# Values of the local stage projected by parity of the head, and their key blocks assembled by ten transfers a tile

## The chip, the cores and the metric

The kernel runs on one core of a Trainium2 chip. The metric is the device time of one launch in microseconds (us). Before the change it is 2748.99 us, the median of three runs between 2748.05 and 2751.7. The engines are named as in the profile: PE is TensorE, DVE VectorE, ACT ScalarE, POOL GpSimd, and SP (SyncE) issues most of the transfers.

## The reference

One sequence of 2048 tokens with 128 channels goes through a causal attention over all tokens (16 heads of 8), and then through six layers of attention in windows, each with a feed-forward part. Everything is in f32. Cut to what matters (constant set-up, masks and the rotary tables are left out, words stand for some expressions):

```python
def shift_tokens(t):                      # half of the channels from the token before
    a, s = jnp.split(t, 2, -1)
    s = jnp.pad(s, ((0, 0), (1, 0), (0, 0)))[:, :-1]
    return jnp.concatenate([a, s], -1)

def local_attention(q, k, v):             # windows of w = 32 tokens, 16 heads of 64
    bq, bk, bv = (y.reshape(b, h, n // 32, 32, d) for y in (q, k, v))
    look = lambda y: concatenate([previous window of y, own window of y], axis=3)
    bk2, bv2 = look(bk), look(bv)         # 64 keys for each window of 32 queries
    sim = jnp.einsum('bhwie,bhwje->bhwij', bq, bk2) * 8.0
    attn = softmax(where(mask, -max, sim), -1)
    return jnp.einsum('bhwij,bhwje->bhwie', attn, bv2)

def attn_layer(x, Wqkv, qs, ksc, Wo):
    q, k, v = heads of x @ Wqkv           # 128 -> 3 x 1024
    q, k = l2norm(q) * qs, l2norm(k) * ksc
    q, k = rotary embedding of both, with a scale that grows for q and falls for k
    return local_attention(q, k, v) @ Wo  # 1024 -> 128

def ffn_layer(x, g, bln, W1, b1, W2, b2):
    a, gate = jnp.split(layernorm(x) @ W1 + b1, 2, -1)
    return a * gelu(gate) @ W2 + b2

x = x + layernorm(attention(layernorm(x), Wq, bq, Wk, bk, Wv, bv, Wo, bo))
y = layernorm(x)
for i in range(6):
    y = attn_layer(shift_tokens(y), ...) + y
    y = ffn_layer(shift_tokens(y), ...) + y
return x + layernorm(y)
```

For this change the line to look at is the last einsum: each window of 32 queries reads the values of 64 keys, those of the window before and its own.

## The kernel before

The first stage is the full attention. It ends near 849 us in the profiled execution, and the change does not touch it. What follows is called the local stage here.

*Tiles and iterations.* The local stage has six layers of 16 tiles, 128 tokens (four windows) a tile: 96 tiles, `NTILE`. They are software-pipelined. Iteration n does the projections of tile n (lag 0), scores and softmax of tile n-1 (lag 1), the product with the values, the output projection and the layer norm of tile n-2 (lag 2), and the feed-forward part of tile n-3 (lag 3). Each engine has its own program; `it(n, t, l)` writes one iteration, and the order inside it is written out by hand. `flat` strings the iterations together: the first 16 are unrolled, the next five layers are a loop on the engine with a body of 16 iterations, and four iterations drain. So ACT, DVE, POOL and PE come back to the loop's head four times. SP's program is unrolled all the way (L548).

*The values before.* `value_projection` (L949) takes 64 keys of a tile at once (`m` is 0 for the first 64, 1 for the rest). It has two matmuls (L954): the even heads' values go to partitions 0 to 63 of a bank, the odd heads' to 64 to 127, so each has 64 output columns on the array. ACT's `values` (L703) copies the bank to `vv`, block 2m+1. `vv` has two halves (tiles alternate) of four key blocks, one for each window: 32 keys of the window before, 32 of its own, for both parities of the head on partitions 0 to 63 and 64 to 127. The projections fill blocks 1 and 3 as they stand. Blocks 2 and 0 are put together by copies from SBUF to SBUF that SP issues: `copied` (L526) makes four after the first half's copy and two after the second's, and `passed` (L537) carries the last window's keys on to the other half, for the next tile, in two. All eight are 32 partitions by 512 values, 64 KB.

*Where the projections stand.* In iteration n, PE projects the first half of tile n behind four q transposes (L945), and the second half of tile n-1 right after the PV block. The PV block (L987 to L999) has one small matmul (L992) for the waits and 64 pairs (L997), each a 32-query by 64-key block of one head.

*What orders the rest.* In one iteration ACT copies q from the bank (L694), POOL multiplies by the sine table (L617) and squares (L623), DVE sums the squares (L1267), adds the rotated part (L1274), later scales (L1280), takes the maxima (L1328) and subtracts them (L1331), and ACT takes the exponential (L755). PE's transposes (L945) and ACT's copies of them (L719) lie in between, and ACT's square for the layer norm (L766) releases PE's last matmul of an iteration (L1096). Weights of the next layer are issued by SP at the layers' ends (L402 is `wv`, L391 and L394 `wqk`), each once its last reader has gone by; they stand in SP's one queue of instructions between the copies.

*Clearing.* Ahead of the local stage DVE clears `kT` (L1239) and `vv` (L1240, 4096 values a partition).

## Time and profile before

| | us |
|---|---|
| timed, median of three (lowest, highest) | 2748.99 (2748.05, 2751.7) |
| the profiled execution, its own time | 2754.7 |
| its span in the trace | 2752.8 |
| PE busy, matmuls | 2351.4 (85%) |
| DVE busy | 2027.6 (74%) |
| ACT busy | 1707.2 (62%) |
| POOL busy | 911.8 (33%) |

The profile is of one execution; its time is 5.7 us over the median of the timed runs. Instructions are grouped by their line in the kernel. Where an engine stood idle before an instruction, the view names what ended the idle time: another engine's instruction, a transfer, or "issue", which means that it waited for nothing that the profile shows. PE's matmuls and its weight loads (PEld) are listed apart, and in f32 a matmul has two records of each. Waits on semaphores, branches and register instructions are in none of the views, though they are in the program.

### The profile page before, as it was taken

To read this page: it belongs to the slowest core of one execution; us is meant where nothing else is said; L and a number is where in the kernel's file an instruction comes from. 1 tells how busy PE (TensorE), PEld (TensorE's weight loads), DVE (VectorE), ACT (ScalarE), POOL (GpSimd) and SP (SyncE) were. 2 spreads that over 40 slices of the span, in tenths; PEclk is the share of its full clock that TensorE was granted. 3 is DMA by queue.
4 is the path that set the end of the run, shared out by engine and by line. 5 is a ranking of instruction groups with operands and counts; after the bars stand their busy time and mean duration, and the time that the engine had idled before them with its cause. 6 is when DMAs were issued, how large, how long until landed. Compare 5 with 4: busy or idle time off the path is not lost. (4 is left out here: it accounts for less than half of the span.)

```text
span 2752.8 us, 95843 instructions
## 1 busy us (share of the span) xinstructions
PE 2351.4 (85%) x36648; PEld 1451.3 (53%) x36648; DVE 2027.6 (74%) x2560; ACT 1707.2 (62%) x3577; POOL 911.8 (33%) x502
## 2 busy tenths in 40 slices
PE   2469868778873999999999999999998999999994
PEld 1113212122221667766766667666676667667674
DVE  5576636346216888888888888888888888888884
ACT  1005534434662777777776777677776777777773
POOL 4100000000002455454454544445444454444440
PEclk7559989899996999999999999999999999999996
DMA  3410020200000111211112111111112111211110
GB/s 101 60 38 1 10 29 1 28 11 1 3 1 8 33 30 31 53 48 29 31 38 57 35 31 30 51 47 30 29 41 58 32 29 30 53 45 34 30 30 24
DMA packets 63130, 89.59 MB, mean 33 GB/s; under 512 B 20050, under 2 KB 31072, under 8 KB 62640
## 3 DMA queue, kind: packets, MB, share of 16 engines
q1 hardware_dynamic: 62062, 81.89, 13.2%
q8 instruction: 313, 5.13, 0.8%
q0 software_dynamic: 608, 1.37, 0.2%
q14 instruction: 147, 1.20, 0.1%
HBM read 28.48 MB, written 4.39 MB: 12 GB/s over the span
## 5 line engine op out<-in xcount | busy, mean ns | idle before, releaser
L617 POOL TENSOR_TENSOR arena<-arena 128x1024 f32<-128x1024 f32 x192 | 466.8, 2431 | 1076.6 <-ACT arena L694 1076.6
L668 ACT ACTIVATE arena<-bank 128x512 f32<-128x512 f32 (+3 forms) x640 | 311.1, 551 | 455.4 <-PE bank L857 272.5
L1167 DVE TENSOR_REDUCE arena<-bank 128x1 f32<-128x1024 f32 (+7 forms) x384 | 339.6, 910 | 204.7 <-PE bank L836 140.8
L945 PEld LDWEIGHTS bank<-ident,arena 128*128 128x128 f32 x3072 | 341.5, 143 | 185.6 <-issue 115.2
L945 PE MATMUL bank<-ident,arena 128*128 128x128 f32 x3072 | 424.4, 281 | 13.1 <-DVE arena L1280 8.2
L719 ACT ACTIVATE arena<-bank 128x512 f32<-128x512 f32 x768 | 419.3, 604 | 25.0 <-PE bank L945 21.1
L939 PE MATMUL bank<-wqk,arena 128*128 128x512 f32 x768 | 390.3, 632 | 35.8 <-issue 22.0
L634 POOL TENSOR_TENSOR arena<-arena 128x1024 f32<-128x1024 f32 x96 | 182.4, 1900 | 631.2 <-ACT arena L694 631.2
L694 ACT ACTIVATE arena<-bank 128x1024 f32<-128x1024 f32 x192 | 196.4, 1023 | 311.0 <-PE bank L939 308.2
L1267 DVE TENSOR_REDUCE arena<-arena 128x16 f32<-128x1024 f32 x192 | 233.4, 1216 | 145.4 <-POOL arena L623 138.9
L833 PE MATMUL bank<-arena 128*128 (+4 forms) x640 | 212.4, 396 | 133.1 <-DMA arena<-in_c_zeros 86.6
L853 PE MATMUL bank<-arena 128*128 (+4 forms) x640 | 209.6, 372 | 47.7 <-ACT arena L668 18.2
L1260 DVE TENSOR_TENSOR arena<-bank,arena 128x1024 f32<-128x1024 f32 x192 | 234.2, 1220 | 14.7 <-ACT arena L694 11.8
L1280 DVE TENSOR_TENSOR arena<-arena 128x1024 f32<-128x1024 f32 x192 | 233.4, 1216 | 7.7 <-ACT arena L714 7.3
L1274 DVE TENSOR_TENSOR arena<-arena 128x1024 f32<-128x1024 f32 x192 | 234.2, 1220 | 1.4 <-POOL arena L617 1.2
L833 PEld LDWEIGHTS bank<-arena 128*128 128x128 bf16 (+1 forms) x640 | 52.6, 100 | 318.0 <-issue 213.5
L954 PE MATMUL bank<-wv,arena 128*64 128x512 f32 x768 | 210.6, 624 | 0.8 <-issue 0.7
L939 PEld LDWEIGHTS bank<-wqk,arena 128*128 128x128 f32 x768 | 133.9, 194 | 145.6 <-issue 118.6
L960 PE MATMUL bank<-arena,wo 128*128 128x128 f32 x1536 | 203.4, 276 | 0.4 <-ACT arena L719 0.4
L960 PEld LDWEIGHTS bank<-arena,wo 128*128 128x128 f32 x1536 | 187.4, 192 | 0.6 <-issue 0.6
L623 POOL TENSOR_TENSOR arena<-arena 128x1024 f32<-128x1024 f32 x96 | 182.2, 1898 | 0.0
L997 PE MATMUL bank<-arena 64*32 64x64 f32 x12288 | 150.3, 228 | 27.5 <-issue 27.5
(148 smaller groups left out, 3544.8 us busy)
## 6 DMA issues: line engine op xcount, KB each, us to landing
arena<-arena SPq DMA_DIRECT2D x768, 64.0 KB, 2.0
arena<-qk_parts SPq DMA_DIRECT2D x72, 128.0 KB
wqk<-in_L_ffn_Wqkv SPq DMA_DIRECT2D x12, 512.0 KB, 3.7
qk_parts<-arena SPq DMA_DIRECT2D x6, 512.0 KB, 2.6
wv<-in_L_ffn_Wqkv SPq DMA_DIRECT2D x6, 512.0 KB, 4.3
wo<-in_L_ffn_Wo SPq DMA_DIRECT2D x6, 512.0 KB, 4.0
w<-in_L_ffn_W SPq DMA_DIRECT2D x6, 341.0 KB, 3.0
out<-x SPq DMA_DIRECT2D x1, 1024.0 KB, 5.1
```

Of the source, the lines that this page charges most:

```text
L617: gp.tensor_tensor(rots[:, s], raw_qk[:, s], tab(l, t, s, 1).to_broadcast([P, H, DH]), ALU.mult).then_inc(done, 1)
L668: act.activation(ring[:, u % 8, lo:QC], bank[:, 4 + u % 3, lo:QC], ACT.Exp, scale=SCALE1).then_inc(exp_done, 1)
L719: act.activation(dst, bank[:, src + b, :].rearrange("p (k t) -> p k t", k=4), ACT.Copy).then_inc(done, 1)
L833: last = mm(bank[:, b, 0:n], qst[:, bass.ds(slot, 1), h, P * t:P * t + P], kst[:, bass.ds(slot, 1), h, j:j + n], start=True, stop=True)
L939: return mm(bank[:, 2 * s + b, :], resid[:, own], wqk[:, 1024 * s + 512 * b:1024 * s + 512 * b + 512], start=True, stop=True)
L945: last = pe.transpose(bank[:, out + b, P * (i % 4):P * (i % 4) + P], src[:, i].rearrange("p h d -> p (h d)"), ident[:, :])
L960: last = mm(bank[:, 2, 0:P], wo[:, i, :], attT[:, i, :], start=i == 0, stop=i == 7, skip_group_check=True)
L1167: ve.tensor_reduce(pmax[:, h * NT + t, c:c + 1], src, AX.X, ALU.max).then_inc(piece_read, 1)
L1260: ve.tensor_tensor(qkr[:, s], bank[:, 2 * s:2 * s + 2, :].rearrange("p b (h d) -> p (b h) d", d=DH), tab(l, t, s, 0).to_broadcast([P, H, D ...
L1267: ve.tensor_reduce(ss[:, s], sq, AX.X, ALU.add).then_inc(done, 1)
L1274: ve.tensor_tensor(halves(qkr[:, s]), halves(qkr[:, s]), halves(rots[:, s])[:, :, ::-1, :], ALU.add).then_inc(done, 1)
L1280: ve.tensor_tensor(qkr[:, s], qkr[:, s], rn[:, s].unsqueeze(2).to_broadcast([P, H, DH]), ALU.mult).then_inc(done, 1)
```

## The change

The values are projected for all 128 keys of a tile at once, and the two projections of a tile now divide the heads: `m` is 0 for the even heads and 1 for the odd ones. Each is one matmul with 128 output columns. ACT copies the bank to a new tile `vn` (two halves by tile, two parities, keys on their own partitions). PE reads from `vn` those key blocks that lie on the right partitions there (window 1 for the even heads, window 3 for the odd). The others are assembled in `vv`, which has three blocks now and no second half, by ten transfers: two that carry the last window of the tile before (`v_passed`), and eight from the tile's own values (`v_copied`), two of which are twice as large. All ten are issued together, behind the second value copy; so the copies that stood at the end of SP's iteration are gone from there. The waits on `v_copied` and `v_passed` follow: PE asks for the carried blocks of its own tile now, and ACT for those of the tile before. DVE clears `vn` (2048 values a partition) in place of `vv`.

```diff
--- before.py
+++ after.py
@@ -239,7 +239,8 @@
         part(2)
         qT = part(8, P)
         kT = part(2, 8, W + P)
-        vv = part(2, WPT, 8, DH)
+        vn = part(2, 2, 8, DH)
+        vv = part(3, 8, DH)
         prob = part(8, 2, 2 * W)
         probT = part(8, P)
         att = part(8, 2, DH)
@@ -523,23 +524,22 @@
                 stack(g + 1, (g + 1) % 2)
             maxima(NHG - 1, (NHG - 1) % 2)
 
-            def copied(n, m):
-
-                par = n % 2
-                wait(sp, v_read, 2 * n + m + 1)
+            def copied(k):
+
+                sp.wait_ge(v_read, 2 * k + 2)
+                wait(sp, pv_ready, k)
+                wait(sp, v_passed, 32 * k)
+                wait(sp, v_copied, 128 * k)
+                own, last = vn[:, k % 2], vn[:, 1 - k % 2]
                 for odd in range(2):
                     r = DH * odd
-                    sp.dma_start(vv[r:r + W, par, 2 * m], vv[r:r + W, par, 2 * m + 1]).then_inc(v_copied, 16)
-                    if m == 0:
-                        sp.dma_start(vv[r + W:r + 2 * W, par, 2], vv[r + W:r + 2 * W, par, 1]).then_inc(v_copied, 16)
-
-            def passed(n):
-
-                wait(sp, pv_ready, n)
-                wait(sp, v_passed, 32 * n)
+                    sp.dma_start(vv[r + W:r + 2 * W, 0], last[3 * W:4 * W, odd]).then_inc(v_passed, 16)
                 for odd in range(2):
-                    r = DH * odd + W
-                    sp.dma_start(vv[r:r + W, 1 - n % 2, 0], vv[r:r + W, n % 2, 3]).then_inc(v_passed, 16)
+                    r = DH * odd
+                    sp.dma_start(vv[r:r + W, 0], own[0:W, odd]).then_inc(v_copied, 16)
+                    sp.dma_start(vv[r:r + W, 1], own[2 * W:3 * W, odd]).then_inc(v_copied, 16)
+                    sp.dma_start(vv[r + W:r + 2 * W, 1], own[W:2 * W, odd]).then_inc(v_copied, 16)
+                    sp.dma_start(vv[r:r + DH, 2], own[DH - r:2 * DH - r, odd]).then_inc(v_copied, 16)
 
             def ends_layer(m):
 
@@ -550,11 +550,10 @@
                     sp.wait_ge(q_proj, n + 1)
                     weights_q(sp, n // NT + 1)
                 if 1 <= n <= NTILE:
-                    copied(n - 1, 1)
+                    copied(n - 1)
                     if ends_layer(n - 1):
                         sp.wait_ge(v_proj, 2 * n)
                         weights_v(sp, (n - 1) // NT + 1)
-                    passed(n - 1)
                 if ends_layer(n - 2):
                     sp.wait_ge(wo_ready, n - 1)
                     weights_o(sp, (n - 2) // NT + 1)
@@ -567,9 +566,6 @@
                 if ends_layer(n - 3):
                     sp.wait_ge(w2_ready, n - 2)
                     weights_2(sp, (n - 3) // NT + 1)
-                if n < NTILE:
-                    wait(sp, v_copied, 96 * n)
-                    copied(n, 0)
             sp.wait_ge(all_done, 1)
             sp.dma_start(out.rearrange("b (t p) c -> p (b t) c", p=P), x[:, :, :]).then_inc(out_done, 16)
             sp.wait_ge(out_done, 16)
@@ -698,9 +694,9 @@
 
                     act.wait_ge(v_proj, 2 * k + m + 1)
                     wait(act, pv_ready, k - 1)
-                    wait(act, v_copied, 96 * (k - 1))
-                    wait(act, v_passed, 32 * (k - 1))
-                    act.activation(vv[:, (t + m) % 2, 2 * m + 1], bank[:, 7, :].rearrange("p (k d) -> p k d", k=8),
+                    wait(act, v_copied, 128 * (k - 1))
+                    wait(act, v_passed, 32 * k)
+                    act.activation(vn[:, (t + m) % 2, m], bank[:, 7, :].rearrange("p (k d) -> p k d", k=8),
                                    ACT.Copy).then_inc(v_read, 1)
 
                 def inverse_norm(s, summed, normed, floor, ln, done):
@@ -948,10 +944,8 @@
 
                 def value_projection(tv, m):
 
-                    wv2 = wv[:, :].rearrange("p (k h d) -> p k h d", h=2, d=DH)
-                    keys = resid[:, P * tv + 2 * W * m:P * tv + 2 * W * m + 2 * W]
-                    for odd in range(2):
-                        last = mm(bank[DH * odd:DH * odd + DH, 7, :], keys, wv2[:, :, odd, :], start=True, stop=True)
+                    heads = wv[:, :].rearrange("p (k h d) -> p k h d", h=2, d=DH)[:, :, m, :]
+                    last = mm(bank[:, 7, :], resid[:, P * tv:P * tv + P], heads, start=True, stop=True)
                     last.then_inc(v_proj, 1)
 
                 def project_output(half):
@@ -987,15 +981,21 @@
                 if on(n, 2):
 
                     pe.wait_ge(pT_read, 2 * (n - 1))
-                    pe.wait_ge(v_copied, 96 * (n - 1))
-                    wait(pe, v_passed, 32 * (n - 2))
+                    pe.wait_ge(v_copied, 128 * (n - 1))
+                    pe.wait_ge(v_passed, 32 * (n - 1))
                     mm(bank[:, 4, 0:1], ident[:, :], mean[:, :], start=True, stop=True)
                     for i in range(8):
                         for j in range(WPT):
                             for odd in range(2):
                                 r = DH * odd
+                                if j % 2 == 0:
+                                    keys = vv[r:r + DH, j // 2, i, :]
+                                elif j // 2 == odd:
+                                    keys = vn[r:r + DH, t % 2, odd, i, :]
+                                else:
+                                    keys = vv[r:r + DH, 2, i, :]
                                 last = mm(bank[W * j:W * j + W, 4 + odd, DH * i:DH * i + DH], probT[r:r + DH, i, W * j:W * j + W],
-                                          vv[r:r + DH, t % 2, j, i, :], start=True, stop=True)
+                                          keys, start=True, stop=True)
                     last.then_inc(pv_ready, 1)
                 if on(n, 1):
 
@@ -1237,7 +1237,7 @@
             ve.wait_ge(x_norm, NT)
             ve.wait_ge(table_ready, 6 * PHASES)
             step(ve.memset(kT, 0.0))
-            step(ve.memset(vv, 0.0))
+            step(ve.memset(vn, 0.0))
             step(ve.memset(mid[:, 0:1], 0.0))
             step(ve.memset(eps, EPS))
             step(ve.memset(tiny, 1e-24))
```

SP's program at the end of the first layer, before: four copies of the layer's last tile (L532, L534), two more behind its second value copy (L532), the issue of the next layer's `wv` (L402), and the two carried blocks (L542). All the tiles' names lie in one `arena`.

```order
L532 DMA arena<-arena 32x512 [waits v_read,v_copied]
L534 DMA arena<-arena 32x512
L532 DMA arena<-arena 32x512
L534 DMA arena<-arena 32x512
L532 DMA arena<-arena 32x512 [waits v_read]
L532 DMA arena<-arena 32x512
L402 DMA wv<-in_L_ffn_Wqkv 128x1024 [waits v_proj]
L542 DMA arena<-arena 32x512 [waits v_passed,pv_ready]
L542 DMA arena<-arena 32x512
```

The same place after the change: one block of ten, and `wv` (now L403) behind it.

```order
L536 DMA arena<-arena 32x512 [waits v_passed,v_copied,pv_ready,v_read]
L536 DMA arena<-arena 32x512
L539 DMA arena<-arena 32x512
L540 DMA arena<-arena 32x512
L541 DMA arena<-arena 32x512
L542 DMA arena<-arena 64x512
L539 DMA arena<-arena 32x512
L540 DMA arena<-arena 32x512
L541 DMA arena<-arena 32x512
L542 DMA arena<-arena 64x512
L403 DMA wv<-in_L_ffn_Wqkv 128x1024 [waits v_proj]
```

Moved: `wv` stood behind two copies of the last tile and ahead of its two carried blocks; now it stands behind all ten.

PE in a later iteration, at the projection behind the q transposes, before (L428 are waits; `wv`, `arena`, `ident` and `bank` are the weights, the values' source, the identity and the PSUM tile):

```order
L1072 ISA
L428 ISA [waits wv_loaded]
L428 ISA [waits v_read]
L954 MATMUL bank<-wv,arena 64x512 [waits gelu_ready]
L954 MATMUL bank<-wv,arena 64x512
L945 MATMUL bank<-ident,arena 128x128 x4
```

The same place after the change:

```order
L1072 ISA
L429 ISA [waits wv_loaded]
L429 ISA [waits v_read]
L948 MATMUL bank<-wv,arena 128x512 [waits gelu_ready]
L941 MATMUL bank<-ident,arena 128x128 x4
```

One instruction of the program is gone in each projection, two records of matmul and two of weight load as the trace counts them; the waits stay. In the PV block the number of matmuls is the same.

## Rows read from the trace of the kernel before

**Rows 1.** The page's busy shares: engine, busy us, share of span, instructions.

```profile
PE 2351.4 (85%) x36648; PEld 1451.3 (53%) x36648; DVE 2027.6 (74%) x2560; ACT 1707.2 (62%) x3577; POOL 911.8 (33%) x502
```

**Rows 2.** Timeline, one regular tile: start, length, engine, line, operation, [idle before <-releaser].

```profile
1903.26 1.02 ACT L694 ACTIVATE arena<-bank 128x1024 f32<-128x1024 f32 x1
...
1906.60 1.18 SPq L532 DMA_DIRECT2D arena<-arena  x2
...
1908.92 1.22 DVE L1267 TENSOR_REDUCE arena<-arena 128x16 f32<-128x1024 f32 x1 [1.75 <-POOL arena L623]
...
1916.37 1.06 ACT L755 ACTIVATE arena<-arena 128x1024 f32<-128x1024 f32 x1 [0.87 <-DVE arena L1331]
...
1917.81 0.59 ACT L703 ACTIVATE arena<-bank 128x512 f32<-128x512 f32 x1
...
1921.54 1.05 PE L997 MATMUL bank<-arena 64*32 64x64 f32 x83
...
1921.59 1.03 ACT L694 ACTIVATE arena<-bank 128x1024 f32<-128x1024 f32 x1
```

**Rows 3.** Timeline, the same tile, TensorE between the k projection and the q transposes.

```profile
1912.30 1.98 PE L939 MATMUL bank<-wqk,arena 128*128 128x512 f32 x4
...
1914.12 0.83 PE L1066 MATMUL bank<-arena,w 128*128 128x128 f32 x6
...
1914.79 0.60 PE L945 MATMUL bank<-ident,arena 128*128 128x128 f32 x4
...
1915.32 1.08 PE L954 MATMUL bank<-wv,arena 128*64 128x512 f32 x4
...
1916.33 0.66 PE L945 MATMUL bank<-ident,arena 128*128 128x128 f32 x4
```

**Rows 4.** List of waits, TensorE: engine, line <- what ended it: us, times, longest.

```profile
PE bank L1096 <- ACT arena L766: 16.7, 62, 0.5
...
PE bank L997 <- issue: 27.5, 24, 2.1
...
PE bank L939 <- issue: 22.0, 9, 4.3
```

**Rows 5.** Timeline and windows, TensorE: a stop in L997, and a regular tile's transposes.

```profile
1654.23 0.32 PE L997 MATMUL bank<-arena 64*32 64x64 f32 x9 [1.83 <-issue]
...
1655.51 3.59 PE L945 MATMUL bank<-ident,arena 128*128 128x128 f32 x16
...
1656.00:1660.00 4.00, 4.00 (x25) 4.00 (x24) 3.44 (x4) 2.66 (x5) 1.20 (x2) 0.62 0.22 53
...
1905.44 1.97 PE L945 MATMUL bank<-ident,arena 128*128 128x128 f32 x16
```

**Rows 6.** Timeline at the loop's second return, and the page's instruction queue.

```profile
1766.61 3.78 PE L939 MATMUL bank<-wqk,arena 128*128 128x512 f32 x4 [3.86 <-issue]
...
1770.58 1.02 ACT L694 ACTIVATE arena<-bank 128x1024 f32<-128x1024 f32 x1 [5.51 <-PE bank L939]
...
q8 instruction: 313, 5.13, 0.8%
```

**Rows 7.** Transfers: page's issue list, SP and PE timelines, landing times of L402.

```profile
arena<-arena SPq DMA_DIRECT2D x768, 64.0 KB, 2.0
...
1774.50 1.19 SPq L532 DMA_DIRECT2D arena<-arena  x2
...
1775.74 0.58 SPq L402 DMA_DIRECT2D wv<-in_L_ffn_Wqkv  x1
...
DMA to landing us min/median/max: 4.1/4.3/5.4
...
1784.79 1.08 PE L954 MATMUL bank<-wv,arena 128*64 128x512 f32 x4
```

**Rows 8.** Timeline before the local stage: the clearing of `vv`, and ACT behind it.

```profile
852.49 3.47 DVE L1240 MEMSET arena<- 128x4096 f32 x1 [0.92 <-DVE arena L1239]
...
856.62 0.59 ACT L683 ACTIVATE arena<-bank 64x512 f32<-64x512 f32 x1 [11.38 <-DVE arena L1245]
```

## The prediction

> **What bounds the kernel now.** I read the page's busy shares first. PE is busy for 85% of the span and more than any other engine [rows 1], and nearly without a gap in the local stage, so a change that shortens PE's work looks like a gain. The timeline of one tile says otherwise. Follow ACT's copy of the q projection (L694) to the next tile's: 1903.26, then POOL's two products (L617, L623), DVE's sum (L1267), which waited 1.75 for POOL, on through DVE to the maximum (L1328), the difference (L1331), ACT's exponential (L755), which waited 0.87 for it, ACT's value copy (L703) and squares, and L694 again at 1921.59 [rows 2]. That loop takes 18.33 us, each link begins where the one before ends, and PE is not in it: PE itself waits on it: the list of waits has PE at L1096 behind ACT 62 times, 16.7 us in all, 0.27 each [rows 4]. So in a regular tile PE has room, and what it saves is waited away.
>
> PE is in front only where it was stopped for instructions ("issue": no semaphore was late). The waits name two such places: L997, 24 times and 27.5 us in all, and L939, 9 times and 22.0 us [rows 4]. In one of the first, PE stood still for 1.83 ahead of the last 9 of the block's 128 records, and then did 16 transposes in 3.59 where a regular tile needs 1.97; the granted clock of that stretch was 0.62, so mostly the lower of the two levels. Both together make that tile some 3.2 longer (1.83 + 1.62, less the room of 0.27) [rows 5]. The largest of the second kind is the return of the loop over layers: PE stood for 3.86, and ACT's L694 waited 5.51 for it [rows 6].
>
> **The change part by part**, against the profiled execution's own 2754.7 us (span 2752.8), which is 5.7 above the median of the three timed runs, 2748.99.
>
> *The projection.* Two matmuls of 64 columns side by side become one of 128, twice a tile. Before, L954 has its four records and the next weight load starts 1.01 after its start. A full-width f32 matmul of 512 columns (L939) takes 1.82 for two, 0.91 each [rows 3]. So 0.10 is saved where L954 follows other small work. Behind the four q transposes it is a little more: from the first of them at 1914.79 to the next ones at 1916.33 are 1.54; four of the sixteen that took 1.97 [rows 5] are 0.49, which leaves 1.05 against 0.91. So 0.24 a tile, 23 us over 96 tiles if PE were the bound. It is not: regular tiles give 0. PE is late in some five tiles a layer (the stops and the tiles after a return), so in five layers 25 x 0.24 = 6, of which I take 5. Term: -5, bounds -23 and 0.
>
> The Trainium skill, "TensorE: Matmul & The Clock Gate", Part 3, has column tiles run at once, with a span of one matmul and some 4 ns a tile. By that the pair cost no more than one full matmul, and this term would be 0 and the sum 5 higher. The trace here differs by the 0.10 above.
>
> *Values and DVE.* ACT's two copies keep their shape. The cleared tile is half as large; the 3.47 of L1240 stand on the way to L683, which waited for DVE [rows 8]. Term: -1.7, bounds -3.5 and 0.
>
> *The transfers.* Before, eight of 64 KB a tile in two groups; now ten (two of 128 KB) in one, all behind the second value copy. SP starts one each 0.6 (1.19 for two), and one lands 2.0 after its issue [rows 7]. From the second copy's end at 1774.50 the last would land at 10 x 0.63 + 2.0 = 8.3 later. The reader is the next tile's L997, 14.9 after such a copy's end (1906.60 to 1921.54) [rows 2]: slack near 6. The first two free the other half of `vn` after 3.3; ACT writes it 11 later (L703 at 1917.81). Queued behind the waiting SP are only weights. One of them gets late: `wv` for the next layer was issued 1.24 after the copy, behind two transfers; now it is behind ten, at +6.3, and with 4.3 to land it arrives at +10.6, near 1785.1. L954 used it at 1784.79 [rows 7]. Late by 0.3 there, up to 1.4 with the slowest landing (5.4), in five layers; L1096 has 0.27 of room. Term: +1.5, bounds 0 and +7.
>
> *PE's instruction stream.* Each projection has four records less (two loads, two matmuls), so eight a tile. The instruction queue brought 313 packets in 5.13 MB [rows 6], 16.4 KB each. I counted the trace's records one by one, register and wait operations included (the views leave those out): the stops of L997 come at the same count in every layer, and the counts differ by multiples of 256, in the unrolled first layer too. So a packet is 256 records, and PE stops when the packet runs out inside the 256 fast records of L997. The first packet edge comes 138 records behind the loop's return. Ahead of that return stand 31 projections, 124 records less, and one more wait (`v_passed` in the third tile): 123 less. The edge moves to 138 + 123 = 261, that is 256 + 5: after the return PE finds five instructions in the packet it has just fetched, and must then wait for the next. A packet fetched with nothing in hand costs 3.86 [rows 6]; the next one is asked for when the first is entered, so I take 3.0 (bounds 0, if both are fetched together, and 3.86). There are four returns: term +12, bounds 0 and +15.4. Nothing hides it, since ACT waits for PE there.
>
> The edges inside the tiles move as well. Before, a layer has two bad ones in L997. By the same count it then has four: at record 238 of the block in the layer's first tile, 212 in the sixth, 232 in the twelfth, and one right behind the block in the seventh. A bad edge costs up to 3.2 [rows 5]; without the slow clock 1.6; one further forward in the block costs less. I take 1.0 a layer more, five layers: +5. If all vanished it would be -25 (two of 2.5, between 1.6 and 3.2, in five layers), if they doubled at full price +25.
>
> The Trainium skill, "Runtime: NRT & Kernel Launch", section "Instruction fetch mechanics", has blocks of 16 KiB, 256 instructions, a fetch forced by a branch that leaves the window, and calls a crossing "mostly hidden". The first two agree with the count. By the last this term of 5 would be 0 and the sum 5 lower; the 27.5 us above speak against it.
>
> **Sum:** -5 -1.7 +1.5 +12 +5 = +11.8, or 2766.5 on the profiled execution; less 5.7 for the timed runs, 2761.
>
> **Rivals.**
> 1. *Nothing to see.* The return's second packet comes in time and the edges are a wash: -5 -1.7 +1.5 gives 2744 to 2749. For it: the loop without PE [rows 2], which is also my base. Against it: PE had 128 records more in hand after the return than it will have.
> 2. *The edges turn out well* (faster). Place: L997. The transfers of the first value copy, which now lie ahead of L997 (the last issue about 1 us before it), are gone, and with them whatever delays PE's fetch there. If each stop shrinks below PE's room, two a layer at 1.6 to 3.2 go, -16 to -32, against +12 at the returns and the 5.2 above: near 2737. It decides if stops in L997 fall below about 0.5. For it: the stops in L997 differ, up to 2.1 and 1.15 in the mean. Against: four edges for two.
> 3. *PE bounds after all* (faster). All of the 0.24 a tile is kept: 2749 - 23 = 2726. For it: the 85%. Against: 62 waits of PE for ACT.
> 4. *The transfers are late in each tile* (slower). If ten in a row go at 1.3 or more each, as single issues do, the last lands after 15, against 14: 1 us x 96, some 2845. Against: most issues take 0.6.
>
> **How the numbers follow.** Forecast 56%, rival 1 21%, rival 2 18%, rival 3 3%, rival 4 2%. A difference of 0.2%, 5.5 us, is about what the runs can tell apart. The forecast is slower by more than that in nearly all its cases (2755 to 2780); rival 1 is the same; rivals 2 and 3 are faster. So slower 0.57, same 0.21, faster 0.22. The forecast's own range is 2752 to 2778; with rivals 1 and 2 let in as far as 8 in 10 asks, 2739 to 2780.
>
> **What would show it.** A regular tile still 18.3 from L694 to L694, with PE's wait at L1096 longer by some 0.2. Behind each return two stops of PE, the second near 3 us after at most a weight load or two of L939. Stops in L997 in the layer's 1st, 6th and 12th tile, none in the 4th and 11th. `wv` landing at or just after the first L954 of the new layer. Wrong, if L694 to L694 shrinks in regular tiles (then PE was the bound), if PE waits for `v_copied` at L992, or if the first L939 behind the return runs through.

## The result

The changed kernel takes 2761.52 us, the median of 20 runs (2750.59 to 2770.13); the kernel before, in 20 runs beside them, 2751.77 (2745.88 to 2761.28). The ratio is 1.0031, 95% interval 1.0020 to 1.0042: slower by about 0.3%. Forecast was 2761 in 2739 to 2780. The time fits, but in part by luck: two terms of the sum were far off, with opposite signs.

The profiled execution has a span of 2761.0 us against 2752.8. Its difference can be laid out along the program from the starts of the first q copy of each tile (L694 before, L690 after):

| us | before | after | difference |
|---|---|---|---|
| up to the first q copy | 865.5 | 860.9 | -4.6 |
| first layer, 16 tiles | 291.2 | 288.8 | -2.4 |
| first tile of the other five layers | 96.0 | 115.4 | +19.4 |
| second to fifteenth tile of those | 1319.4 | 1308.6 | -10.8 |
| last tile of four layers (loop's return) | 95.6 | 103.1 | +7.5 |
| the rest | 85.2 | 84.2 | -0.9 |

Two lines of the page follow. PE's busy time is 36 us less than in [rows 1]; about half of that is matmuls of the first stage that this trace lacks (x36112 against x36648, where the change takes away 384). The instruction queue is unchanged from [rows 6] but for one packet:

```profile
PE 2315.3 (84%) x36112; PEld 1493.0 (54%) x36264; DVE 2027.0 (73%) x2560; ACT 1704.5 (62%) x3577; POOL 904.1 (33%) x502
...
q8 instruction: 312, 5.11, 0.8%
```

The boundary of two layers is where the time went. The timeline at the loop's first return and in the tile behind it (start, length, engine, line, operation, idle before):

```profile
1456.42 1.21 PE L935 MATMUL bank<-wqk,arena 128*128 128x512 f32 x1 [3.56 <-issue]
...
1459.35 2.72 PE L935 MATMUL bank<-wqk,arena 128*128 128x512 f32 x3 [1.71 <-issue]
...
1462.26 1.02 ACT L690 ACTIVATE arena<-bank 128x1024 f32<-128x1024 f32 x1 [7.08 <-PE bank L935]
...
1466.16 1.19 SPq L536 DMA_DIRECT2D arena<-arena  x2
...
1474.85 0.58 SPq L403 DMA_DIRECT2D wv<-in_L_ffn_Wqkv  x1
...
1478.90 1.44 PE L948 MATMUL bank<-wv,arena 128*128 128x512 f32 x2 [3.82 <-DMA wv<-in_L_ffn_Wqkv]
...
1480.64 0.60 ACT L699 ACTIVATE arena<-bank 128x512 f32<-128x512 f32 x1 [3.75 <-PE bank L948]
...
1486.04 1.03 ACT L690 ACTIVATE arena<-bank 128x1024 f32<-128x1024 f32 x1
```

PE stops twice, 3.56 and, one matmul record later, 1.71, where it stopped once in [rows 6]; ACT's q copy waits 7.08 against 5.51. Then the second thing: SP begins the ten transfers at 1466.16 and reaches `wv` (now L403) only at 1474.85, 8.7 later. PE is idle from 1475.08 and waits 3.82 for the weights, ACT's value copy waits 3.75 for PE. In [rows 7] `wv` was issued 1.24 after the first transfer.

PE also comes for `wv` earlier than before: 8.9 to 9.0 behind the end of the second value copy in all five layers, where the kernel before has 9.8 to 10.5. There PE was stopped on the way, in the first tile of each layer; at the place of [rows 7]:

```profile
1781.77 1.98 PE L939 MATMUL bank<-wqk,arena 128*128 128x512 f32 x4 [1.35 <-issue]
```

Of the nine stops of L939 in [rows 4] four are the returns, 16.1 in all, and five are this one, 0.9 to 1.5 each. Counted in the trace's records it lies whole steps of 256 from the stops in L997, so it is an edge of a packet too, and the change moved it away.

The wait for `wv` is not the whole price. Behind it the granted clock is 0.50 to 0.62 in four of the five layers, so mostly the lower of its two levels (1.2 and 2.4 GHz), and 1.00 in the last. The windows of the third and the sixth layer (columns: PE, PEld, DVE, ACT, POOL busy, granted clock, DMA share, GB/s):

```profile
1478.90:1483.00 4.10, 4.09 (x16) 3.29 (x17) 2.12 (x3) 1.53 (x4) 0.67 (x1) 0.58 0.00 0
2409.50:2413.50 4.00, 4.00 (x21) 2.86 (x22) 3.16 (x4) 2.27 (x8) 1.71 (x1) 1.00 0.00 0
```

The first tile takes 22.5 to 25.5 in the four, 20.9 in the last.

The list of waits of PE (us in all, times, longest), which answers to [rows 4]:

```profile
PE bank L935 <- issue: 24.0, 11, 4.0
...
PE bank L997 <- issue: 21.0, 19, 1.6
...
PE bank L948 <- DMA wv<-in_L_ffn_Wqkv: 14.6, 5, 3.8
...
PE bank L948 <- issue: 5.8, 5, 1.3
...
PE bank L1096 <- ACT arena L762: 18.4, 66, 0.5
...
PE bank L1082 <- DVE arena L1338: 19.0, 46, 2.6
```

Five layers pay 14.6 for `wv`. The stops in L997 are fewer and shorter, 21.0 against 27.5; a new one stands behind the block, ahead of L948, in each layer's seventh tile, 5.8 in five. The last line, in the kernel before, was

```profile
PE bank L1082 <- DVE arena L1338: 6.3, 17, 2.4
```

That is where PE's shorter projection went: into waits for DVE (L1082, 19.0 against 6.3) and for ACT (18.4 against 16.7). A regular tile shows it, q copy to q copy and the projection behind the q transposes:

```profile
1908.72 1.03 ACT L690 ACTIVATE arena<-bank 128x1024 f32<-128x1024 f32 x1
...
1920.72 1.02 PE L948 MATMUL bank<-wv,arena 128*128 128x512 f32 x2
...
1921.58 0.60 PE L941 MATMUL bank<-ident,arena 128*128 128x128 f32 x4
...
1927.15 1.02 ACT L690 ACTIVATE arena<-bank 128x1024 f32<-128x1024 f32 x1
```

From L690 to L690 it is 18.43 here. Of the 70 tiles that are neither first nor last of the five layers, 34 take 18.30 to 18.40, as many as in the kernel before [rows 2]. The projection runs for 0.86 up to the next transposes, against 1.01 in [rows 3]. PE is faster and the tile is not. That the waits come from the projection, experiment 2 shows.

A stop in L997, in the twelfth tile of the second layer, and the window behind it (columns as above):

```profile
1361.36 1.38 PE L997 MATMUL bank<-arena 64*32 64x64 f32 x117
...
1364.11 0.33 PE L997 MATMUL bank<-arena 64*32 64x64 f32 x11 [1.36 <-issue]
...
1364.50:1367.50 3.00, 3.00 (x22) 2.48 (x23) 2.71 (x3) 1.69 (x4) 2.51 (x2) 1.00 0.00 0
```

Against [rows 5] the stop is 1.36 instead of 1.83 and the granted clock behind it is 1.00, the higher level, instead of 0.62. The eleventh tiles of 21.6 to 21.8 (three of five before) are gone, and the longest tile inside a layer is 19.9. That is one execution: in experiment 1, with the same instructions on PE, one twelfth tile takes 21.6, and the granted clock behind its stop is 0.50.

The clearing answers to [rows 8]:

```profile
849.60 1.76 DVE L1240 MEMSET arena<- 128x2048 f32 x1 [0.49 <-DVE arena L1239]
...
852.01 0.59 ACT L679 ACTIVATE arena<-bank 64x512 f32<-64x512 f32 x1 [9.24 <-DVE arena L1245]
```

1.76 instead of 3.47, and ACT starts on it as before.

### The profile page after: what moved, and what is told of

It is laid out like the page before. It is cut to its first block and busy times, and to the rows that moved or that the text cites. A ratio compares the mean times of both kernels' runs of the same rounds, so it can differ in the third digit from the quotient of the medians.

```text
span 2761.0 us, 95117 instructions
## 1 busy us (share of the span) xinstructions
PE 2315.3 (84%) x36112; PEld 1493.0 (54%) x36264; DVE 2027.0 (73%) x2560; ACT 1704.5 (62%) x3577; POOL 904.1 (33%) x502
## 5 line engine op out<-in xcount | busy, mean ns | idle before, releaser
L941 PEld LDWEIGHTS bank<-ident,arena 128*128 128x128 f32 x3072 | 357.6, 143 | 138.5 <-issue 103.8
L941 PE MATMUL bank<-ident,arena 128*128 128x128 f32 x3072 | 414.8, 278 | 11.6 <-DVE arena L1280 8.9
L690 ACT ACTIVATE arena<-bank 128x1024 f32<-128x1024 f32 x192 | 196.5, 1024 | 324.5 <-PE bank L935 320.2
L829 PE MATMUL bank<-arena 128*128 (+4 forms) x609 | 202.3, 396 | 144.1 <-DMA arena<-in_c_zeros 92.0
L849 PE MATMUL bank<-arena 128*128 (+4 forms) x615 | 202.1, 371 | 33.4 <-ACT arena L664 20.4
L948 PE MATMUL bank<-wv,arena 128*128 128x512 f32 x384 | 212.2, 633 | 20.3 <-DMA wv<-in_L_ffn_Wqkv 14.6
L829 PEld LDWEIGHTS bank<-arena 128*128 128x128 bf16 (+1 forms) x640 | 52.6, 100 | 322.7 <-issue 218.1
L849 PEld LDWEIGHTS bank<-arena 128*128 128x128 bf16 (+1 forms) x640 | 59.3, 98 | 200.7 <-issue 101.7
```

Of the source, the lines that this page charges most:

```text
L829: last = mm(bank[:, b, 0:n], qst[:, bass.ds(slot, 1), h, P * t:P * t + P], kst[:, bass.ds(slot, 1), h, j:j + n], start=True, stop=True)
L849: last = mm(bank[:, b, lo:QC], kst[:, bass.ds(slot, 1), h, P * kt:P * kt + P], qst[:, bass.ds(slot, 1), h, QC * qc + lo:QC * qc + QC], sta ...
L941: last = pe.transpose(bank[:, out + b, P * (i % 4):P * (i % 4) + P], src[:, i].rearrange("p h d -> p (h d)"), ident[:, :])
```

## The experiments

All are compared with the kernel before, run beside them on the same chip; ratios with 95% intervals. "Tile" means the time from one tile's first q copy to the next one's, averaged over the five layers behind the first.

**1. `wv` first.** SP issues the next layer's `wv` ahead of the ten transfers.

```diff
-                    copied(n - 1)
                     if ends_layer(n - 1):
                         sp.wait_ge(v_proj, 2 * n)
                         weights_v(sp, (n - 1) // NT + 1)
+                    copied(n - 1)
```

> The changed kernel, with SP issuing the next layer's wv ahead of the ten transfers of the layer's last tile instead of behind them. Theory A (the queue on SP made wv late): the profile of the changed kernel has PE waiting 14.6 us in five places for wv, and the layer's first tile takes 25.5, 23.8, 22.5, 22.7, 20.9 from L690 to L690. Those waits go to about 0, the first tiles come to 19 to 20.5, and the time falls by 10 to 17 us, from 2761 to 2744-2751. Rival B (the first tile is long because PE came out of the loop's return late, and wv only lies in front of what is late anyway): the wait for wv goes, the tile stays within 1 us, the time falls by less than 4 us.

Measured: 2747.09, ratio 0.9994 (0.9978 to 1.0011). The same place of its timeline:

```profile
1451.37 1.21 PE L935 MATMUL bank<-wqk,arena 128*128 128x512 f32 x1 [3.68 <-issue]
...
1454.57 2.72 PE L935 MATMUL bank<-wqk,arena 128*128 128x512 f32 x3 [1.98 <-issue]
...
1457.47 1.02 ACT L690 ACTIVATE arena<-bank 128x1024 f32<-128x1024 f32 x1 [7.48 <-PE bank L935]
...
1461.13 0.33 SPq L403 DMA_DIRECT2D wv<-in_L_ffn_Wqkv  x1
...
1470.81 1.02 PE L948 MATMUL bank<-wv,arena 128*128 128x512 f32 x2
...
1476.71 1.02 ACT L690 ACTIVATE arena<-bank 128x1024 f32<-128x1024 f32 x1
```

Both stops of the return are still there (3.68, 1.98), so rival B had its chance: but `wv` goes out at 1461.13, L948 waits for nothing, and the first tile takes 19.05 in the mean instead of 23.08. The last tile stays at 25.5. So in the profiled executions the late `wv` costs 4.0 a layer, 20 us in five. By the timed runs it is some 10 us (the ratios 1.0031 and 0.9994; 5 to 16 if both intervals are allowed for). Rival B falls.

**2. Two halves.** The projection is cut by keys, so that PE has the records of the kernel before, with all else changed.

```diff
-                    last = mm(bank[:, 7, :], resid[:, P * tv:P * tv + P], heads, start=True, stop=True)
+                    for half in range(2):
+                        keys = resid[:, P * tv + DH * half:P * tv + DH * half + DH]
+                        last = mm(bank[DH * half:DH * half + DH, 7, :], keys, heads, start=True, stop=True)
```

> The changed kernel, with each value projection cut into two matmuls of 64 keys, so that PE has its eight records a tile back, and everything else (ten transfers, vn, wv behind them) stays. Theory A (places of PE's stops follow from the count of records alone): the stops return to record 233 of L997 in the layer's fourth tile and 238 in its eleventh, as in the kernel before; behind the loop's return PE stops once (3.6 to 3.9) and not twice; the waits for wv stay near 14 us. Returns -7, tiles inside a layer about +8 to +11: 2759 to 2768. Rival (the stops belong to the transfers that now lie elsewhere): stops stay in the sixth and twelfth tile, two at each return, and the time is 2761 plus up to 23 for the dearer projection.

Measured: 2753.64, ratio 1.0015 (1.0001 to 1.0028), below the range. The places are as theory A has them: stops at records 233 and 238 of the fourth and eleventh tile, and one stop at the return:

```profile
1461.22 3.43 PE L935 MATMUL bank<-wqk,arena 128*128 128x512 f32 x4 [3.51 <-issue]
...
1479.47 1.08 PE L950 MATMUL bank<-wv,arena 128*64 128x512 f32 x4 [1.68 <-DMA wv<-in_L_ffn_Wqkv]
```

The sizes were wrong. The wait for `wv` is 8.1 in all (1.68 here), not 14: it goes out 6.9 to 7.4 behind the value copy, and PE, with its old records, comes for it at 9.3 to 9.6. The tiles inside a layer take 262.2 against 261.7 in the changed kernel: no +8 to +11. At the same two records the stops are 1.62 in the mean (0.94 to 2.05, ten stops) against 2.00 (1.45 to 2.27) in the kernel before, and no eleventh tile exceeds 20.0. (These lengths, and those of L997 in the expectations, count from the start of the last record ahead of a stop to that of the next, 0.2 more than the idle time in the views.) PE's wait for DVE is as short as in the kernel before, where the changed kernel has 19.0:

```profile
PE bank L1084 <- DVE arena L1340: 4.9, 9, 2.6
```

So that wait is where the time of the shorter projection went.

**3. Padding of the changed kernel.** 31 matmuls of one column, 124 records, ahead of the local stage.

```diff
+            for _ in range(31):
+                mm(bank[:, 0, 0:1], ident[:, :], ident[:, 0:1], start=True, stop=True)
             for t in range(NT):
                 pe.wait_ge(x_norm, t + 1)
```

> The changed kernel, with 31 matmuls of one column ahead of the local stage, where PE waits some 26 us for DVE: 124 records, nothing else. Theory A: the packet edge moves from 6 records behind the loop's head to 138, so each return has one stop again (the second, 1.7 us in the profile, goes), and the stops in L997 move to records 210, 183, 230, 197, 244 of the layer's third, eighth, ninth, fourteenth and fifteenth tile. Returns -7; tiles inside a layer -5 to +5: 2749 to 2760. Rival C (the returns are longer because of what the transfers do there): two stops at each return as now, L997 stops in the sixth and twelfth tile, 2758 to 2765.

Measured: 2760.28, ratio 1.0037 (1.0022 to 1.0052). The return, and the wait for `wv` behind it:

```profile
1458.22 3.57 PE L937 MATMUL bank<-wqk,arena 128*128 128x512 f32 x4 [3.65 <-issue]
...
1477.00 1.12 PE L950 MATMUL bank<-wv,arena 128*128 128x512 f32 x2 [2.78 <-DMA wv<-in_L_ffn_Wqkv]
```

One stop, then all four records: the last tile falls from 25.78 to 23.76, four times 2.0, and the stops in L997 appear at records 210, 230 and 244 of the third, ninth and fifteenth tile, as counted. But the tiles inside a layer now take 264.3 against 261.7. Over the profiled execution the returns give 8.1 and the first tiles 10.1 (their waits for `wv` are 11.8 in all), the tiles inside the layers take 13.1, and the stretch ahead of the first q copy is 6.5 longer, no more than it differs between other runs here (856.2 to 868.4). The place was predicted, the price was not, and the time alone could not have told.

**4. Padding of the kernel before.** 33 such matmuls, 132 records, nothing else.

> The kernel before, with 33 matmuls of one column ahead of the local stage: 132 records, nothing else. Theory A: the edge moves from 138 records behind the loop's head to 6, and the kernel before gets a second stop of 1.5 to 3 us at each of the four returns; stops in L997 come at records 239, 173, 212, 251, 184, 217 of the layer's first, sixth, seventh, eighth, twelfth and fourteenth tile. Returns +6 to +8, tiles inside a layer 0 to +8: 2757 to 2768 against 2752. Rival C: nothing moves, 2749 to 2755.

Measured: 2771.86, ratio 1.0086 (1.0065 to 1.0107), about 22 us slower (18 to 29 by the interval), a little over the range. Its first return:

```profile
1454.57 1.22 PE L941 MATMUL bank<-wqk,arena 128*128 128x512 f32 x1 [3.70 <-issue]
...
1457.48 2.72 PE L941 MATMUL bank<-wqk,arena 128*128 128x512 f32 x3 [1.69 <-issue]
...
1460.39 1.02 ACT L694 ACTIVATE arena<-bank 128x1024 f32<-128x1024 f32 x1 [7.19 <-PE bank L941]
```

The kernel before now has the changed kernel's two stops (3.70 and 1.69), at the same place. The last tile goes from 23.91 to 25.96, the tiles inside a layer from 263.9 to 266.2. No instruction of the local stage differs. Rival C falls: neither the transfers nor the projection makes the second stop.

**5. Two halves and `wv` first**, experiments 1 and 2 together. **6. The transfers alone**: the kernel before, its eight copies together behind the second value copy, `wv` ahead of them.

```diff
                 if 1 <= n <= NTILE:
-                    copied(n - 1, 1)
                     if ends_layer(n - 1):
                         ...
+                    wait(sp, v_copied, 96 * (n - 1))
+                    sp.wait_ge(v_read, 2 * n)
+                    copied(n - 1, 0)
+                    copied(n - 1, 1)
                     passed(n - 1)
...
-                if n < NTILE:
-                    wait(sp, v_copied, 96 * n)
-                    copied(n, 0)
```

> The changed kernel with both: each value projection as two matmuls of 64 keys (PE's records as in the kernel before) and wv issued ahead of the ten transfers. What is left of the change against the kernel before is where the transfers stand, and the smaller clearing. Theory A (the transfers ahead of L997 made the fetch of PE's next packet later, by about 0.4 us a stop, and the clock fell in three of five eleventh tiles): wait for wv 0, one stop a return, L997 stops at records 233 and 238 of about 1.6 us instead of 2.0, eleventh tile 19.8 instead of 21.6; 2739 to 2745. Rival (the stops do not care for the transfers, the shorter ones were chance): 2746 to 2750, as the kernel before less the clearing.

> The kernel before, with its eight copies, projection and tiles unchanged, but all eight issued together behind the second value copy, and wv ahead of them: only the time of the transfers moves. Theory A: no transfer runs beside L997 any more; its stops at records 233 and 238 fall from 2.0 to about 1.6 us in the mean, the eleventh tile from 21.6 to 19.8; 2738 to 2746 against 2749. Rival: the same stops, 2747 to 2752.

Measured: 2748.87, ratio 0.9976 (0.9958 to 0.9993), and 2748.35, ratio 0.9970 (0.9955 to 0.9985); the kernel before beside them took 2754.51, so the ratios count, not the times. The stop in L997 in the second layer's fourth tile, with a window over it, in the kernel before and in experiment 6 (columns as above):

```profile
1210.60:1215.70 5.10, 3.06 (x124) 2.04 (x122) 3.57 (x5) 4.44 (x11) 2.51 (x2) 1.00 0.23 55
...
1215.72 0.33 PE L997 MATMUL bank<-arena 64*32 64x64 f32 x11 [2.06 <-issue]
```

```profile
1214.40:1219.40 5.00, 3.58 (x125) 2.34 (x124) 4.18 (x6) 4.68 (x12) 2.55 (x2) 1.00 0.01 3
...
1219.47 0.33 PE L997 MATMUL bank<-arena 64*32 64x64 f32 x11 [1.32 <-issue]
```

The transfers are gone from beside the stop (55 GB/s to 3). Over five layers the stops at record 233 fall from 1.99 in the mean to 1.55 in experiment 6 and 1.69 in 5; those at 238 only from 2.02 to 1.93 and 1.91, less than they differ among themselves. That half of theory A holds for the first of the two places and isn't settled for the second. The other half doesn't hold: in experiment 6 the eleventh tile still takes 21.6 to 21.8 in three of five layers, and the tiles inside a layer 263.5 against 263.9. What it gains lies at the boundary, the last tile 23.23 against 23.91 and the first 18.52 against 19.20. Why the clock fell behind that stop in three of five layers in the kernel before and in 6, and in none of 2 and 5, stays open.

**7 and 8. PE unrolled**, on the changed kernel with `wv` first, and on the kernel before.

```diff
-            flat(pe, it)
+            for n in range(NTILE + 4):
+                it(n, n % NT, n // NT)
```

> The changed kernel with wv issued ahead of the transfers and PE's program of the local stage unrolled (no loop on PE; ACT, DVE and POOL keep theirs). Theory A (what is lost at a layer's end is PE's branch: its packets are asked for only then): the layer's last tile falls from 25.5 to about 18.5, four times 7, against which the stops in L997 move from layer to layer: 2747 - 28 = 2719, between 2712 and 2730. Rival D (the layer's end is long because ACT, DVE and POOL return to their loops too, and the weights change there): last tile over 21, time over 2735.

> The kernel before with PE's program of the local stage unrolled, nothing else. Theory A: the layer's last tile falls from 23.8 to about 18.5, four times 5.3: 2749 - 21 = 2728, between 2718 and 2738. Its distance to the changed kernel with wv first, unrolled, is then at most 10, as no return is left to differ. Rival D: last tile over 21, time over 2740.

Measured: 2732.58, ratio 0.9915 (0.9892 to 0.9937), and 2745.46, ratio 0.9967 (0.9952 to 0.9983). By the ratios that is 22 us against experiment 1 (28 were asked for) and 9 against the kernel before (21). PE's stops at the return are gone, but the last tile takes 21.5 in both, not 18.5; the time of 7 lies between theory A and rival D. Rival D named the cause; ACT's q copy at that place in the changed one:

```profile
1749.81 1.02 ACT L690 ACTIVATE arena<-bank 128x1024 f32<-128x1024 f32 x1 [2.70 <-issue]
```

ACT itself stands for 2.70, and for nothing that a semaphore shows: 2.7 to 3.1 at all four returns of both. Its own return had lain beside PE's.

**9 to 12. All engines unrolled**: `flat` itself written out, on the changed kernel with `wv` first (9), on the kernel before (10), on experiment 5 (11) and on experiment 6 (12).

> The changed kernel with wv ahead of the transfers and the local stage unrolled on all engines (before: on PE alone, where the layer's last tile still took 21 to 22 us and ACT's own return to its loop stood in it with 2.7 us). If what is left at a layer's end is the returns of ACT, DVE and POOL, the last tile falls to 18.4 to 19.2 and the time by 10 to 14 us against the form unrolled on PE alone, to about 0.987 of the kernel before. Rival: the last tile is long because the weights change there; it stays over 20.5, and the time within 4 us of the form unrolled on PE alone.

> The kernel before with the local stage unrolled on all engines. Theory: its last tiles fall to 18.4 to 19.2 as well, about 10 to 14 us under the form unrolled on PE alone, 0.992 of the kernel before. Without returns the changed kernel (with wv first) then differs from it only by the tiles inside a layer and the clearing: the changed one is faster by 4 to 14 us. Rival (the change has a cost in every tile that the returns hid): the two are equal within 3 us.

> The changed kernel with wv first, all unrolled, and each projection as two matmuls of 64 keys: the price of the projection on PE alone, in a program in which packet edges fall at other places in each layer, so that their places even out. Theory (PE is not the bound in a regular tile): 0 to 6 us slower than with one matmul, by the few tiles in which PE is late. Rival (PE bounds): 15 to 25 us slower.

> The kernel before, all unrolled, with its eight copies behind the second value copy and wv ahead of them: the price of transfers that run beside L997, with packet edges evened out. Theory (they make the stops of L997 longer by some 0.4 us, and clock drops follow): 5 to 10 us faster than the kernel before, all unrolled. Rival: within 3 us of it.

Measured, against the kernel before at 2750.11: 2697.03, ratio 0.9804 (0.9777 to 0.9831); 2707.60, 0.9849 (0.9823 to 0.9875); 2703.89, 0.9833 (0.9809 to 0.9857); 2707.25, 0.9841 (0.9815 to 0.9866). The last tile falls to 18.47 in 9: the returns of all engines were what was left, and the rival with the weights falls. The gain is larger than asked for, since the tiles inside the layers became shorter too (18.43 in the mean against 18.72 in experiment 1), which none of the theories had (the last section). Without returns the changed kernel with `wv` first is ahead of the kernel before (10.6 by the medians; the intervals overlap at their ends). 11 lies 6.9 over 9, just past the end of what was expected of a projection that costs a little and far from the 15 to 25 of one that bounds, but the intervals overlap: not settled. 12 equals 10: the transfers beside L997 cost nothing that the time shows, and the rival of that expectation holds. Experiment 9 is about 2% faster than both kernels.

## Why the prediction was right

*The bound.* Right. The loop from q copy to q copy keeps its 18.3, PE's savings turn up as waits. Only their place was missed: they lie at L1082 for DVE, not at L1096. Rival 3 is refuted by that, and by the two halves of experiment 2, which make a tile inside a layer 0.04 longer where it asked for 0.24. The term of -5 for the projection can't be read apart from the stops.

*The clearing* (-1.7): 3.47 to 1.76, as forecast. The other 2.9 of the -4.6 ahead of the first q copy lie at DVE's 0.43 shorter gap and in the first stage, which was not changed: between the profiled runs here that start moves from 856.2 to 868.4.

*`wv`* (+1.5, bounds 0 and +7): mis-sized, and by far; it came to some +10 by the timed runs and +19 in the tiles of the profiled execution. The mechanism stood in the prediction, ten issues of 0.63 and 4.3 to land, and two of the five layers have just that: `wv` goes out at +6.3. But PE waits 2.1 and 2.2 there, not 0.3. The first mistake was the time of need: the +10.3 of [rows 7] held PE's own stop of 1.35, an edge that the change moves, and without it PE comes at +9.0. The second was to take the median of a queue's issues where ten stand in a row: in the other three layers one or two of them took 1.7 to 2.1, and `wv` went out at +7.9 to +8.8. By these rows the wait of 14.6 is the 1.5 forecast, about 6.7 for the earlier need and about 6.3 for the slow issues. The third is what stands behind the wait, the lower clock in four layers, which had no term. In the changed kernel 101 of SP's 996 transfers from the first q copy on take over 1.2, before 41 of 804.

*The loop's return* (+12, bounds 0 and +15.4): the mechanism is right, shown from both sides by experiments 3 and 4; the size was 3.0 a return; the second stop is 1.7 to 2.0 in the changed kernel, and a last tile differs by 1.9 to 2.1 with it. The edge was counted at 5 records behind the loop's head and is at 6.

*The edges in the tiles* (+5): places right, price wrong, in sign too. Counted were records 238, 212 and 232 of the first, sixth and twelfth tile; the trace has 239, 213 and 233. But behind a return the first tile doesn't stop at 239, where PE comes late; in the second layer, into which no return leads, it does:

```profile
1152.33 0.32 PE L997 MATMUL bank<-arena 64*32 64x64 f32 x8 [1.36 <-issue]
```

The fourth edge, behind the block in the seventh tile, costs PE 5.8 in five layers (L948). So two stops in L997 are left, as many as before, and with the higher clock behind them: -10.8 instead of +5. Some 5.6 of that are the three eleventh tiles that no longer fall to the lower clock (21.7 in the mean against 19.8 for the other two); the rest isn't taken apart. Rival 2 had a part of this (shorter stops without transfers beside them, 1.6 to 1.8 against 2.0 in the means of experiments 2, 5 and 6), though not its consequence. Its sum leaves out one of its own terms: with the 5.2 it is near 2732, not 2737.

In the profiled execution, then, the returns, the tiles inside a layer and the projection came to -3.3 where the sum had +12, and the first tiles to +19.4 where it had +1.5: errors of 15 and 18 that cancel. That the time came out at the 2761 forecast is luck, and so in part is the direction. Slower was forecast mainly for the returns; without the late `wv` (experiment 1) they and the gains in the tiles leave no difference from the kernel before.

The Trainium skill, "Runtime: NRT & Kernel Launch", section "Instruction fetch mechanics", calls a crossing from one block to the next "mostly hidden". In L997, where the records are shortest, it is not, in any run here: where the edge lies past record 210 of the block, a stop is 0.8 to 2.3 us from start to start. In experiments 3 and 4 only records ahead of the stage were added, and the stops moved with the count.

## What to carry to other kernels

Ahead of a shorter instruction stream, count where its packets' edges will lie, above all behind a loop's return and inside runs of very short matmuls: eight records less a tile made each last tile 1.9 longer here, while the faster arithmetic made no regular tile shorter. When transfers are gathered into one block, look for what stands behind them in that queue and is needed once in a while, and price it with the slow issues, not the median; and ask whether the time at which it was needed holds a stop that the change takes away. And where one engine's return to a loop shows in the chain, look for the others' beside it before the loop is taken apart on that engine alone.

## What the runs showed of the hardware

*A loop costs in every tile, not only at its return.* With all engines unrolled the shortest tiles take 17.8 to 18.0, where 18.3 was the least behind the first layer before. The end of ACT's chain, up to the next q copy, in the tile of [rows 2] and in experiment 9 (L702, L705 and L685 there):

```profile
1920.92 0.31 ACT L711 ACTIVATE arena<-arena 128x16 f32<-128x16 f32 x1
1921.34 0.22 ACT L714 ACTIVATE arena<-arena 128x16 f32<-128x16 f32 x1
```

```profile
1525.57 0.31 ACT L702 ACTIVATE arena<-arena 128x16 f32<-128x16 f32 x1
1525.91 0.22 ACT L705 ACTIVATE arena<-arena 128x16 f32<-128x16 f32 x1
1526.04 1.00 ACT L685 ACTIVATE arena<-bank 128x1024 f32<-128x1024 f32 x1
```

L714 starts 0.11 behind L711 in the loop and 0.03 unrolled, the q copy 0.03 behind L714's end and 0.09 ahead of it. The kernel before has both forms in one run: 0.03 in every tile of its unrolled first layer from the third on, 0.11 in every tile of the loop. DVE's L1331 has 0.03 and 0.13 to 0.16. Unrolling PE alone (8) left ACT's 0.11 as it was.

Not each such gap counts. POOL's first product, which reads a table by the layer's register, started in the kernel before 0.28 after the q copy's end (1904.28):

```profile
1904.56 2.37 POOL L617 TENSOR_TENSOR arena<-arena 128x1024 f32<-128x1024 f32 x1 [2.63 <-ACT arena L694]
```

Unrolled, it starts 0.08 after it (1508.76), but takes longer and ends later, 3.17 behind the q copy against 2.65 (in the median 2.91 against 2.66):

```profile
1507.75 1.01 ACT L685 ACTIVATE arena<-bank 128x1024 f32<-128x1024 f32 x1
...
1508.84 3.09 POOL L608 TENSOR_TENSOR arena<-arena 128x1024 f32<-128x1024 f32 x1 [1.75 <-ACT arena L685]
```

The views leave register instructions out, so the chain showed these gaps as nobody's. That they come from an engine's own loop is shown; which of its register uses costs them, no run took apart.

*A return costs by the engine that comes last.* PE's alone was worth 2.4 (23.91 to 21.55, kernel before), all engines' together 5.2 (to 18.73).
